# The experts' gate product as three float32r products of high and low terms

## What was changed

The gate weights are loaded to `gate_raw` and split into a high part (a float32r copy on ScalarE, `GH`) and a low part (the rest, by a subtraction on VectorE, `GL`), one expert after the other, between the steps of the last batch's body. The low part takes the place of the raw weights; the high part lies where the projections' weights and inputs lay. Each tile's transposed rows are split in the same way: ScalarE copies them out of PSUM twice, as float32 for the up product and as a float32r high part, and VectorE subtracts (`rows_low`). The gate product of a tile, two float32 products of 128 rows by 512 columns, becomes six float32r products: high by high, high by low and low by high, for each of the two blocks of channels. It waits for the tile's low part. The loads of gate weights come earlier in the bodies, those of up weights later; their number is the same.

```diff
@@ -83,12 +83,12 @@
 ORDER_LAST = [
-    "S0 S1 B0 B1 M S2 B2 PV1 PV2 B3 MM V0 LR LD V1 S3 B4 OT PV0 S4 "
-    "XB YT0 S5 B5 YT1 B6 B7 S6 B8 S7 B9 S8 S9 WO0 WO1 ST LW",
-    "B0 B1 M B2 S0 MM DW B3 S1 PV1 PV2 RV S2 S3 LN B4 S4 B5 PV0 OT "
+    "S0 S1 B0 B1 M S2 B2 GH0 GH1 PV1 PV2 GL0 GL1 B3 MM V0 LR LD V1 S3 B4 OT PV0 S4 "
+    "XB YT0 S5 B5 YT1 B6 B7 S6 B8 S7 B9 GH2 GH3 S8 S9 WO0 WO1 ST LW",
+    "B0 B1 M B2 S0 MM DW B3 GH4 S1 PV1 PV2 RV S2 S3 LN B4 S4 B5 GH5 PV0 OT "
     "S5 B6 S6 B7 B8 XN0 XN1 S7 S8 S9 LW B9 R0 R1",
-    "B0 M B1 B2 MM DW PV1 PV2 B3 RK B4 OT B5 SC0 B6 SC1 B7 SC2 B8 PV0 LW B9 SC3",
-    "LW TE B0 B1 LT PV1 PV2 DW B2 B3 OT B4 B5 PV0 B6 B7 B8 B9",
+    "B0 GL2 GL3 M B1 B2 MM DW PV1 PV2 GH6 B3 RK B4 OT B5 SC0 B6 SC1 B7 SC2 B8 PV0 LW B9 GH7 SC3",
+    "LW TE GL4 B0 B1 LT PV1 PV2 DW B2 B3 OT GL5 GL6 GL7 B4 B5 PV0 B6 B7 B8 B9",
 ]
 OF_BEFORE = ("LR", "XB", "YT", "WO", "ST", "RV", "LN", "XN", "R", "RK", "SC")
@@ -241,14 +241,24 @@
+        with nc.sbuf_tensor("gate_high", [P, NE, CC, NI], F32) as gate_high, \
+                nc.sbuf_tensor("xsT_parts", [P, 2, 2, CC * P], F32) as xsT_parts:
+            pass
         wq = sb("wq", [P, 2, CC, C])
         wc = sb("wc", [P, 2, CC, LAT])
         wk = sb("wk", [P, 2, 1, C])
+        xT = sb("xT", [P, 2, CC, T])
+        parts = [[sb(f"part{i}{s}", [P, CC, T], BF16) for s in range(3)] for i in range(2)]
+        rest = sb("rest", [P, CC, T])
+        x_in = sb("x_in", [P, CC, T])
+
         wv = sb("wv", [P, 2, 1, C])
         wo = sb("wo", [P, 2, CC, C])
         wr = sb("wr", [P, CC, NE])
         bias = sb("bias", [P, C])
-        gate = sb("gate", [P, NE, CC, NI])
+        with nc.sbuf_tensor("gate_raw", [P, NE, CC, NI], F32) as gate_raw:
+            pass
+        gate_low = sb("gate_low", [P, NE, CC, NI])
         up = sb("up", [P, NE, CC, NI])
         down = sb("down", [P, NE, IC, C])
@@ -266,11 +276,7 @@
         minus_half = sb("minus_half", [P, TT])
         padding = sb("padding", [P, ROW])
-        x_in = sb("x_in", [P, CC, T])
-        xT = sb("xT", [P, 2, CC, T])
         cT = sb("cT", [P, 2, 1, T])
-        parts = [[sb(f"part{i}{s}", [P, CC, T], BF16) for s in range(3)] for i in range(2)]
-        rest = sb("rest", [P, CC, T])
         vv = sb("vv", [P, TT, NH * VW + HS - 1])
         row_max = sb("row_max", [P, GH, TT])
         max_parts = sb("max_parts", [P, 3, GH, TT], BF16)
...
@@ -518,9 +529,16 @@
                         sp.dma_start(xr[:, :, 0:C], tokens[:, bass.ds((past(b, g) - 1) * TT, TT), :]).then_inc(xr_in, 16)
                     elif name == "LW":
-                        e, dst, w = b * 2 + g // 2, (gate, up)[g % 2], (gate_w, up_w)[g % 2]
+                        if order is first_body:
+                            e, of_gate = g, True
+                        elif order is last_body:
+                            e, of_gate = NE // 2 + g, False
+                        else:
+                            of_gate = g % 2 == 0
+                            e = b * 2 + 2 + g // 2 if of_gate else (b - 1) * 2 + g // 2
+                        dst, w, landed = (gate_raw, gate_w, gate_in) if of_gate else (up, up_w, up_in)
                         sp.dma_start(dst[:, bass.ds(e, 1)].rearrange("p o k n -> p (o k) n"),
-                                     w[bass.ds(e, 1)].rearrange("o (k p) n -> p (o k) n", p=P)).then_inc(gate_up_in, 16)
+                                     w[bass.ds(e, 1)].rearrange("o (k p) n -> p (o k) n", p=P)).then_inc(landed, 16)
             run(0, PROLOGUE, U0, 0)
             bodies(run, sp.Fori)
@@ -596,9 +614,15 @@
                 i = 2 * pair + odd
                 expert = expert_of(i)
-                pe.wait_ge(xsT_ready, i + 1)
+                pe.wait_ge(xsT_low, i + 1)
                 wait(pe, silu_done, i)
-                times(pa[:, 2, :], xsT[:, odd, :], gate, expert, CC).then_inc(gate_ready, 1)
+                terms = [(r, w, c) for c in range(CC) for r, w in ((0, 0), (0, 1), (1, 0))]
+                for r, w, c in terms:
+                    rows = xsT_parts[:, r, odd, c * P:(c + 1) * P]
+                    weights = (gate_high, gate_low)[w][:, bass.ds(expert, 1), c, :].rearrange("p o n -> p (o n)")
+                    last = nc.tensor.matmul(pa[:, 2, :], rows.bitcast(F32R), weights.bitcast(F32R),
+                                            start=(r, w, c) == terms[0], stop=(r, w, c) == terms[-1])
+                last.then_inc(gate_ready, 1)
                 if follows:
                     turn_inner(*tile(pair, odd, -1))
@@ -606,6 +630,7 @@
                 i = 2 * pair + odd
                 expert = expert_of(i)
+                pe.wait_ge(xsT_ready, i + 1)
                 wait(pe, h_ready, i)
                 times(pa[:, 3, :], xsT[:, odd, :], up, expert, CC).then_inc(up_ready, 1)
                 if more:
@@ -773,7 +798,8 @@
                             for n in range(U_END - SLOTS, U_END):
                                 if slot(n) >= 2:
                                     wait_read(pe, n, 0, 0)
-                            pe.wait_ge(gate_up_in, 2 * NE * 16)
+                            pe.wait_ge(gate_split, NE)
+                            pe.wait_ge(up_in, NE * 16)
                             pe.wait_ge(tables_ready, 1)
                             turn_rows(0, 0)
                         first_step(*tile(0, 0, u), follows=u > 0)
@@ -832,6 +858,8 @@
                 act.wait_ge(xsT_psum, i + 1)
                 wait(act, up_ready, i - 1)
                 nc.scalar.activation(xsT[:, odd, :], pv[:, 0, 0:CC * P], ACT.Copy).then_inc(xsT_ready, 1)
+                nc.scalar.activation(xsT_parts[:, 0, odd, :].bitcast(F32R), pv[:, 0, 0:CC * P], ACT.Copy)\
+                    .then_inc(xsT_high, 1)
             def inner_turned(pair, odd):
                 i = 2 * pair + odd
@@ -903,6 +931,18 @@
                         nc.scalar.activation(route[:, 2 * u:2 * u + 2, :].rearrange("p t e -> p (t e)"), pa[:, s, 0:2 * NE],
                                              ACT.Exp, scale=-1.0)\
                             .then_inc(unit_read[s], 1)
+                    elif name == "GH":
+                        if u == 0:
+                            act.wait_ge(gate_in, NE * 16)
+                            for m in range(CC):
+                                act.wait_ge(mid_ready[m], 2 * NB)
+                                apart(act)
+                                act.wait_ge(low_ready[m], 2 * NB)
+                                apart(act)
+                                act.wait_ge(parts_out[m], spilled(m, NB))
+                                apart(act)
+                        nc.scalar.activation(gate_high[:, u].bitcast(F32R), gate_raw[:, u], ACT.Copy)\
+                            .then_inc(gate_high_ready, 1)
                     elif name == "F0":
                         if u == 0:
                             rows_turned(0, 0)
@@ -948,6 +988,12 @@
                 wait(dve, hT_psum, i - 1)
                 V.tensor_tensor(hh[:, odd, :], pa[:, 3, :], silu[:, odd, :], ALU.mult).then_inc(h_ready, 1)
+            def rows_low(pair, odd):
+
+                dve.wait_ge(xsT_high, 2 * pair + odd + 1)
+                V.tensor_tensor(xsT_parts[:, 1, odd, :].bitcast(F32R), xsT[:, odd, :], xsT_parts[:, 0, odd, :],
+                                ALU.subtract).then_inc(xsT_low, 1)
+
             def keep(pair, odd):
                 dve.wait_ge(xs_in[odd], pair * 16 + 16)
                 apart(dve)
@@ -980,8 +1026,10 @@
                     outer(*tile(pair, odd, -2))
                 keep(pair, odd)
-            def second_step(pair, odd, norm_too=True):
+            def second_step(pair, odd, norm_too=True, more=True):
                 inner(pair, odd)
+                if more:
+                    rows_low(*tile(pair, odd, 1))
                 if norm_too:
                     norm(*tile(pair, odd, -2))
@@ -1149,10 +1197,16 @@
                             V.tensor_copy(pad_tab[:], next_row[:]).then_inc(ends_ready, 1)
                     elif name in ("TE", "TL"):
                         make_tables(early=name == "TE")
+                    elif name == "GL":
+                        dve.wait_ge(gate_high_ready, u + 1)
+                        V.tensor_tensor(gate_low[:, u].bitcast(F32R), gate_raw[:, u], gate_high[:, u], ALU.subtract)\
+                            .then_inc(gate_split, 1)
                     elif name == "F0":
+                        if u == 0:
+                            rows_low(0, 0)
                         first_step(*tile(0, 0, u), outer_too=u > 1)
                     elif name == "F1":
-                        second_step(*tile(0, 0, u), norm_too=u > 1)
+                        second_step(*tile(0, 0, u), norm_too=u > 1, more=u < EARLY - 1)
                     elif name == "FE":
                         for k in range(-2, 0):
                             outer(*tile(0, 0, EARLY + k))
@@ -1174,14 +1228,19 @@
             bodies(chain.counted(run), dve.Fori)
```

(14 more changed lines are left out.)

## What the kernel has to compute

```python
q = x @ Wq; c = x @ Wc; k = c @ Wk; v = c @ Wv
y = softmax(causal(q @ k.T / 4)) @ v            # 16 heads of 16 channels
x = layernorm(x + y @ Wo + bo)
route = sigmoid(x @ router_w)                   # 8 experts
e, p = argmax(route), max(route)                # of each token
h = silu(x @ gate_w[e]) * (x @ up_w[e])         # 256 -> 512
x = layernorm(x + p * (h @ down_w[e]))          # 512 -> 256
```

## Baseline

| | |
|---|---|
| time, median of 3 runs | 412.64 us (411.59 to 412.71) |
| the profiled execution | 414.39 us, span of its trace 412.6 us |
| TensorE matmul busy | 360.5 us (87%), 2290 instructions |
| VectorE busy | 257.0 us (62%) |
| ScalarE busy | 170.7 us (41%) |
| GpSimd busy | 140.6 us (34%) |
| chain that ended last | TensorE 65%, VectorE 12%, DMA 5%, GpSimd 4%, ScalarE 4% |
| gate products (L574) on that chain | with the up products 20% of the span |
| TensorE in 300 to 400 us | busy 99.44 of 100 us, granted clock 1.00 |
| TensorE in 240 to 260 us | busy 14.97 of 20 us, granted clock 0.83 |

### Its profile

How to read it: one execution, slowest core, us unless ns; L and a number is a source line. 1 busy time by engine, 2 the same in 40 slices (tenths; PEclk the granted TensorE clock), 3 DMA queues, 4 the chain that set the end, 5 groups by cost and what they waited for, 6 DMA issues and landing times.

```text
span 412.6 us, 8400 instructions
## 1 busy us (share of the span) xinstructions
PE 360.5 (87%) x2290; PEld 218.6 (53%) x2291; DVE 257.0 (62%) x705; ACT 170.7 (41%) x329; POOL 140.6 (34%) x196
## 2 busy tenths in 40 slices
PE   1687897799898998999899967998899999999991
PEld 1554454356475565655365523774556566665651
DVE  5589684676998869986759670558533444343441
ACT  2212573466646676563564654252122221222220
POOL 2220530324533465250541262134512333233323
PEclk9978998999999999995899896999999999999998
DMA  5267157654656855567164348113211111111100
GB/s 158 76 224 212 50 160 211 196 181 131 202 143 209 257 167 178 154 192 212 59 179 136 124 153 274 33 27 132 88 53 33 42 45 37 42 47 39 35 2 0
DMA packets 37967, 50.47 MB, mean 122 GB/s; under 512 B 5424, under 2 KB 29107, under 8 KB 37939
## 3 DMA queue, kind: packets, MB, share of 16 engines
q1 hardware_dynamic: 34496, 44.68, 35.9%
q0 software_dynamic: 1872, 4.22, 2.9%
q10 hardware_dynamic: 1571, 1.23, 1.0%
HBM read 31.88 MB, written 17.33 MB: 119 GB/s over the span
## 4 chain that ended last, share of the span: by engine, by line
PE 65%; DVE 12%; issue 5%; DMA 5%; POOL 4%; ACT 4%; SPq 2%; POOLq 0%; DVEq 0%; ACTq 0%
PE pa L574 20%; PE pb L574 8%; PE pv L725 8%; PE pa L555 7%; PE pb L692 6%; PE pa L661 5%; PE pb L585 2%; DVE rest L1048 2%; DVE row_max L1078 2%; PE pa L663 2%; DMA x_in<-x_turned_dram 2%; SPq L447 2%; PE pa L732 1%; ACT probs L880 1%; POOL part L1238 1%
## 5 line engine op out<-in xcount | busy, mean ns | idle before, releaser
L880 ACT ACTIVATE probs<-pb 128x512 f32<-128x512 f32 x160 | 89.9, 596 | 47.8 <-PE pb L692 46.3
L1214 POOL TENSOR_SCALAR_AFFINE_SELECT probs<-probs 128x512 f32<-128x512 f32 x64 | 39.6, 636 | 97.1 <-ACT probs L880 97.0
L661 PE MATMUL pa<-down 96*128 96x256 bf16 (+3 forms) x256 | 67.9, 322 | 5.4 <-DMA down<-qk_stacks 2.9
L692 PE MATMUL pb<-down 99*128 99x512 bf16 (+3 forms) x256 | 60.4, 312 | 5.5 <-ACT probs L880 4.7
L663 PE MATMUL pa<-causal,ident_b 128*128 128x128 bf16 x256 | 51.1, 231 | 0.0
L725 PE MATMUL pv<-probs,vv 128*32 128x256 f32 (+3 forms) x512 | 45.9, 481 | 3.4 <-POOL probs L1214 3.4
L1228 POOL DMA_INDIRECT out_dram<-probs,zi x23 | 25.1, 1090 | 69.1 <-DVE probs L974 67.5
L574 PE MATMUL pa<-gate,probs 128*128 x92 | 45.4, 618 | 2.1 <-ACT probs L834 1.7
L949 DVE TENSOR_TENSOR probs<-pa,probs 128x512 f32<-128x512 f32 x23 | 15.9, 690 | 47.2 <-PE pa L574 42.1
L574 PE MATMUL pb<-down,probs 128*128 x184 | 43.8, 381 | 1.5 <-ACT probs L840 1.5
L1074 DVE TENSOR_REDUCE row_max<-pa 128x1 f32<-128x384 f32 x64 | 35.2, 550 | 14.2 <-PE pa L663 14.1
(11 more groups left out here) (148 smaller groups left out, 503.4 us busy)
## 6 DMA issues: line engine op xcount, KB each, us to landing
qk_stacks<-part SPq DMA_DIRECT2D x84, 128.0 KB, 2.1
down<-qk_stacks SPq DMA_DIRECT2D x28, 384.0 KB, 4.9
gate<-L_ffn_gate_w_dram SPq DMA_DIRECT2D x8, 512.0 KB, 3.9
up<-L_ffn_up_w_dram SPq DMA_DIRECT2D x8, 512.0 KB, 6.2
down<-L_ffn_down_w_dram SPq DMA_DIRECT2D x8, 512.0 KB, 5.0
xs<-expert_rows SPq DMA_DIRECT2D x23, 129.0 KB, 2.1
x_in<-x_turned_dram SPq DMA_DIRECT2D x4, 512.0 KB, 6.7
xr<-L_attn_x_dram SPq DMA_DIRECT2D x4, 512.0 KB, 3.7
```

Of the source, the lines that this page charges most:

```text
L661: nc.tensor.matmul(dst[:, 0:w], q_stack[0:KS, hh_, qt * P:w], k_stack[0:KS, hh_, 0:w], start=True, stop=False)
L692: return nc.tensor.matmul(pb[:, u % 2, col:col + w], k_stack[0:KM, hh_, kt * P:(kt + 1) * P], q_stack[0:KM, hh_, kt * P:T], start=True, st ...
L880: nc.scalar.activation(probs[:, u, :], pb[:, u % 2, :], ACT.Exp, scale=SCORE_SCALE)\
L1214: return g_.affine_select(out=view, in_=view, pattern=[[0, k] for k in blocks] + [[1, P]], compare_op=ALU.is_ge, fill=0.0, base=0, channel ...
```

## On the chip

Run time went up by 1.3%.

The kernel became slower: 418.63 us (median of 4 runs, 417.56 to 420.08) against 412.12 us for the kernel before on the same chip (4 runs, 410.84 to 412.71). The ratio is 1.0132, with a 95% interval of 1.0094 to 1.017. The profiled execution took 419.05 us, with a span of 417.0 us in its trace. The traced execution of the kernel before took longer than its median (414.39 us, span 412.6), so that the two traces differ by 4.4 us, and the medians by 6.5.

A forecast was written before the change was run, and what follows sets the result against it. TensorE, never pausing from 300 us, was taken as the bound: 8.2 us gained by shorter gate products less 6.8 us of waits and split gave about 1.4 us faster, 411.2 us. Range 407.8 to 414.2 us, 0.45 for faster.

The forecast's parts named there:

- The gate product becomes 0.34 us shorter, 7.8 us in all: TensorE's gate product: six float32r passes, 1.38 us, replace 1.72 us; 7.8 us over 23 tiles, some 0.4 more at the first.
- In a steady tile two copies and a subtraction fit under the down product, at a cost of 0.05 us: Steady tiles: low part ready at about 336.85 us, no slack left; 0.05 us a tile allowed, 0.9 us in all.
- The first, second and seventh tile pay 0.8, 0.6 and 0.8 us: Tiles with no down product between transposes and gate product: the added wait is bare, about 0.8, 0.6 and 0.8 us.
- The sixth tile's subtraction waits behind the last early tile's norm, 2.9 us: Sixth tile, VectorE queue: subtraction behind early tiles' norms; gate product begins near 300.5 us, not 297.57, a loss of 2.9 us.
- No other tile waits: the fifth stands at nothing in the sum: Early tiles: the 6.0 us of losses names the first, second, sixth and seventh tiles and the steady allowance, no fifth tile.
- A wait costs its length: TensorE's waits for the low part: summed at their lengths, together 6.0 us with the steady allowance, no term for lower clock.
- 0.8 us of the split in the last batch reaches the path: Last batch: eight ScalarE copies of about 1.06 us, eight VectorE subtractions of about 1.2; about 0.8 us of copies reaches the path.
- The most likely way to the other side: Last batch: the split's copies hold up the exponentials by 4 us in place of 0.8, giving 414.4 us; slower had 0.27.

## Afterwards

### Why the prediction was wrong

The prediction was 1.4 us faster; the kernel became 6.5 us slower by the medians (1.3%, 0.9 to 1.7%). The main cause: the gate product now hangs on a subtraction on VectorE, which at the fifth and sixth tile, at the turn from the early to the steady tiles, stands in the queue behind other work. TensorE waited 10.3 us for it in all, 7.3 of them at these two tiles, and ran at a lower clock after these two waits. With the same work on every engine but no wait for the low part (the product of low rows and high weights left out of the result) the kernel took 409.04 us, a ratio of 0.9891 (0.983 to 0.9951) to the kernel before, and 8.7 us less than the changed kernel from the first expert tile's transposes to the end.

Step by step:

- *The gate product becomes 0.34 us shorter, 7.8 us in all.* Right: 1.72 us became 1.39 us, 7.6 us over 23 tiles, and the first tile's, at a lower clock, gave 0.5 us more (3.57 to 2.72 us), where the prediction had 0.4. With the wait for the low part taken out, TensorE was busy for 138.8 us from the first tile's transposes on, against 146.1 before, and 4.9 us of these 7.3 reached the time (155.1 us against 160.0).
- *In a steady tile two copies and a subtraction fit under the down product, at a cost of 0.05 us.* Right, and better: the low part was ready in time, the tile's period fell by the whole 0.33 us, and the 0.9 us set aside were not needed.
- *The first, second and seventh tile pay 0.8, 0.6 and 0.8 us.* Near: TensorE waited 1.30, 0.42 and 1.30 us there, of which 0.56 us at the first and at the seventh had been there before, for the one copy; 0.74, 0.42 and 0.74 us are new.
- *The sixth tile's subtraction waits behind the last early tile's norm, 2.9 us.* Right, in size and in mechanism: 3.46 us of waiting, against 0.56 before. With that subtraction put ahead of the norm, and the fifth tile's ahead of the second table pass, the wait was 1.36 us.
- *No other tile waits: the fifth stands at nothing in the sum.* This is the first step that failed. The order of VectorE's work was followed for the sixth tile and not for the fifth, whose subtraction stands behind the second pass of the tables, 6.2 us of small operations. The fifth tile's gate product waited 3.84 us. The trace of the kernel before had the sign: there the transposes of the fourth tile's inner values waited 1.4 us for VectorE's product of gate and up (L949), which stands at the same place behind the tables, while the gate product ran meanwhile:

```profile
289.13 0.66 PE L585 MATMUL pb<-ident,probs 128*128 128x128 f32 x4 [1.41 <-DVE probs L949]
```

- *A wait costs its length.* This is the second step that failed. Behind the long waits TensorE was granted a clock of 0.58 and 0.65 on average over the stretches, that is, half of full speed (1.2 of 2.4 GHz) for most of them. Gate product, transposes and up product of the fifth tile took 6.07 us (290.75 to 296.82), those of the seventh, at full clock, 3.65 us (312.09 to 315.74). Of the sixth, without the transposes, they took 4.84 us (305.58 to 310.42), where 3.65 less 0.43 would be 3.2. That is 2.4 and 1.6 us, 4.0 us together, on top of the waits. The Trainium skill, page "TensorE: Matmul & The Clock Gate", part 1, has the array at 1.2 GHz as its state when idle and at 2.4 GHz when busy. The traces agree: with the subtraction put ahead of the tables a down product of eight passes took 3.78 us at a granted clock of 0.50, twice the 1.89 us that it takes elsewhere.
- *0.8 us of the split in the last batch reaches the path.* Not shown, either way. The stretch of the last batch with the split took 0.6 us more in the changed kernel's trace than before (49.65 against 49.03 us), but 47.40 to 49.61 us in the four other kernels with the split. With the weights split but the old gate product the kernel took 412.86 us, ratio 1.0042 (0.9946 to 1.0138), which does not place it. That the split isn't what made the kernel slower is shown by the kernel without the wait, which has the split and is faster than the kernel before.

Between the two traces the account closes: from the first expert tile's transposes on the changed kernel took 163.8 us against 160.0. TensorE was busy for 3.8 us less (some 8 us by the shorter gate products, less 4.0 of clock) and idle for 7.6 us more, of which 7.2 are the waits above (10.3 us for the low part against 3.1 us at these places before). The two things left out of the forecast are 2.4 us of new waiting at the fifth tile (3.84 less the 1.41 before) and 4.0 us of clock, 6.4 us together; by the traces it missed by 5.8 us (1.4 faster to 4.4 slower). By the medians it missed by 7.9 us, and for the 2.1 us between the two no trace shows a place. The most likely way to the other side, as the prediction put it, was the split's copies holding up the exponentials of the last batch, and no run shows that.

What moving the subtraction could not mend: with the fifth tile's subtraction put ahead of the tables, the gate product had no wait, but the next down product waited 2.95 us for the VectorE operation that reads an earlier one out of PSUM, and ran at half clock. That kernel was not faster than the changed one (1.013, 1.0062 to 1.0197, against the kernel before). In the changed kernel VectorE was busy for 8.2 of the 10 us from 280 to 290 us. With the sixth tile's subtraction put ahead of the norm as well, that tile's wait fell to 1.36 us, and the stretch to the end took 161.1 us, 2.7 less than in the changed kernel and still 1.1 more than before. What stays open: how much of the 8.7 us is the clock alone, since no run kept the waits and the clock apart. The rows at the two tiles give 4.0 us; TensorE's busy time, 3.5 us less for the same matmuls without the wait, agrees roughly.

### What to carry to other kernels

A new dependency on an engine's result costs what stands ahead of it in that engine's queue, at every place where the step occurs: go through each odd place (first, last, the seams of loops) and not only the steady loop, and look in the trace before the change for short waits on that engine, which show where it is already behind. Price a gap on TensorE with the clock behind it: here 7.3 us in two long waits took another 4.0 us of lower clock, while waits of 1.36 and 1.96 us in two other kernels took none. Moving one operation forward in a queue that was late moved the wait here and saved nothing; taking the dependency away saved it, but only with a part of the result left out. Whether another engine could do the subtraction in time was not tried.

### What the runs showed of the hardware

A float32 product of 512 columns holds TensorE for two passes of 0.43 us; the float32r product of the same width holds it once for 0.23 us (1.39 us for six), so that three of them cost 0.69 us against 0.86. That had been read from the rows before and held. Not expected was that the low clock could outlast two whole down products: with the fifth tile's subtraction ahead of the tables, TensorE was granted 0.50 from 291.9 to 301.0 us, although it was busy for 8.29 us of these 9.1 (the first figures of the row are the length and the busy time, the third from the end is the clock); with the sixth tile's moved as well it was 0.50 from 293.4 to 302.6 us, busy for 8.38 of 9.2:

```profile
291.90:301.00 9.10, 8.29 (x21) 6.26 (x22) 3.20 (x10) 0.60 (x1) 4.87 (x7) 0.50 0.22 59
```
